# Top-k attention: the reciprocal of the totals and the token's share, made by GpSimd in place of VectorE

## What was changed

GpSimd makes the inverse of the totals as a power with the exponent -1, from a constant tile of -1 that it fills once, and multiplies it by the token's mask. Both steps stand between the kept weights and the diagonal of the same tile. VectorE's `shares`, with its two instructions and its wait, goes. GpSimd also waits once, ahead of the first group, for the masks.

```diff
@@ -1585,7 +1585,7 @@
             scores_sb, left, exps, kept = ([cut(HEADS3 * KEYS).rearrange("p (h k) -> p h k", h=HEADS3) for _ in range(2)] for _ in range(4))
             best = [cut(HEADS3 * 32).rearrange("p (h r e) -> p h r e", h=HEADS3, r=4) for _ in range(2)]
             minus_max, total, share = ([cut(HEADS3) for _ in range(2)] for _ in range(3))
-            inverse, here_p = cut(HEADS3), cut(1)
+            inverse, minus_one, here_p = cut(HEADS3), cut(HEADS3), cut(1)
             best_exps = [[cut(32) for _ in range(HEADS3)] for _ in range(2)]
             diagonal = cut(HEADS3 * P).rearrange("p (h s) -> p h s", h=HEADS3)
             mixT = [cut(P, K1) for _ in range(2)]
@@ -1601,9 +1601,9 @@
             kept_ok, share_ok, diag_ok, m_made, m_ok = (sig(k) for k in (
                 "kept_ready", "share_ready", "diagonal_ready", "mixT_made", "mixT_ready"))
             f_made, f_ok, film_used, xf_ok, xf_steps = (sig(k) for k in ("film_made", "film_ready", "film_used", "xf_ready", "xf_steps"))
-            wv_steps, topk, shift_ok, bias_in, film_steps = (sig(k) for k in (
-                "wv_steps", "topk_steps", "shift_ready", "film_bias_in", "film_steps"))
-            ones_ok, taken_ok = sig("mixT_ones"), sig("taken_ready")
+            wv_steps, inverse_set, shift_ok, bias_in, film_steps = (sig(k) for k in (
+                "wv_steps", "minus_one_set", "shift_ready", "film_bias_in", "film_steps"))
+            ones_ok, taken_ok, inverse_ok3 = sig("mixT_ones"), sig("taken_ready"), sig("inverse3_ready")
             fine, TF = sig("search_steps"), 8 * HEADS3
             with nc.Block() as block:
                 @block.sync
@@ -1788,19 +1788,13 @@
                         dve.wait_ge(*s_made(g * G))
                         dve.tensor_copy(kT, banks[1][:, 0:GK]).then_inc(k_ok.sem, 1)
 
-                    def shares(chain, n):
-                        u = n % 2
-                        dve.wait_ge(*total_ok(n + 1))
-                        chain.then(dve.reciprocal(inverse, total[u]))
-                        dve.tensor_scalar(share[u], inverse, quarter_mask[:, n:n + 1], None, ALU.mult).then_inc(share_ok.sem, 1)
-
                     def searched(n, r, h):
                         return fine(TF * n + 8 * r + h + 1)
 
                     def replaced(n, r, h):
                         return fine(TF * n + 8 * r + 4 + h + 1)
 
-                    def tile(chain, n):
+                    def tile(n):
                         g, j, u = n // G, n % G, n % 2
                         dve.wait_ge(*s_ok(n + 1))
                         for r in range(4):
@@ -1815,8 +1809,6 @@
                                 src = left if r else scores_sb
                                 dve.wait_ge(*searched(n, r, h))
                                 dve.match_replace(left[u][:, h, :], best[u][:, h, r, :], src[u][:, h, :], TAKEN).then_inc(fine.sem, 1)
-                            if r == 0 and n:
-                                shares(chain, n - 1)
                             if r == 1 and j == 2 and g + 1 < NG:
                                 keys(g + 1)
 
@@ -1830,11 +1822,8 @@
                     dve.scalar_tensor_tensor(out=text_shift, in0=all_mean[:], scalar=-1.0, in1=all_rstd[:], op0=ALU.mult, op1=ALU.mult)
                     dve.scalar_tensor_tensor(out=shift, in0=all_mean[:], scalar=-1.0, in1=rstd, op0=ALU.mult, op1=ALU.mult).then_inc(shift_ok.sem, 1)
                     dve.wait_ge(*shift_ok(1))
-                    chain = Chain(dve, topk)
                     for n in range(B):
-                        tile(chain, n)
-                    shares(chain, B - 1)
-                    topk.close(chain.n)
+                        tile(n)
 
                 @block.gpsimd
                 def _(pool):
@@ -1868,6 +1857,10 @@
                             pool.tensor_scalar(flat(left[u]), flat(left[u]), TAKEN, None, ALU.is_equal).then_inc(taken_ok.sem, 1)
                             pool.wait_ge(*taken_ok(n + 1))
                             pool.tensor_tensor(flat(kept[u]), flat(left[u]), flat(exps[u]), ALU.mult).then_inc(kept_ok.sem, 1)
+                            pool.wait_ge(*total_ok(n + 1))
+                            pool.tensor_tensor(inverse, total[u], minus_one, ALU.pow).then_inc(inverse_ok3.sem, 1)
+                            pool.wait_ge(*inverse_ok3(n + 1))
+                            pool.tensor_tensor(share[u], inverse, quarter_mask[:, bass.ds(n, 1)].to_broadcast([P, HEADS3]), ALU.mult).then_inc(share_ok.sem, 1)
                             pool.wait_ge(*share_ok(n + 1))
                             pool.wait_ge(*m_made(n))
                             pool.tensor_tensor(diagonal, ident[:].unsqueeze(1).to_broadcast([P, HEADS3, P]), wide(share[u], P),
@@ -1881,18 +1874,21 @@
 
                     pool.wait_ge(*spread_ok(1))
                     pool.tensor_tensor(rstd, all_spread[:], minus_half[:, 0:1].to_broadcast([P, B]), ALU.pow).then_inc(rstd_ok.sem, 1)
+                    pool.memset(minus_one, -1.0).then_inc(inverse_set.sem, 1)
+                    pool.wait_ge(*inverse_set(1))
+                    pool.wait_ge(*shift_ok(1))
                     group(0, first=True)
                     with pool.Fori(1, NG) as g:
                         group(g)
                     modulate(NG - 1, G - 1)
             for s in (ctx_ok, q_made, k_made, q_ok, k_ok, xf_ok, xf_steps, xn_ok):
                 s.close(NG)
-            for s in (spread_ok, rstd_ok, shift_ok, ones_ok):
+            for s in (spread_ok, rstd_ok, shift_ok, ones_ok, inverse_set):
                 s.close(1)
             fine.close(TF * B)
             wv_steps.close(4)
             bias_in.close(32)
-            for s in (v_made, v_ok, s_made, s_ok, neg_ok, exp_ok, total_ok, taken_ok, kept_ok, share_ok, diag_ok,
+            for s in (v_made, v_ok, s_made, s_ok, neg_ok, exp_ok, total_ok, taken_ok, kept_ok, share_ok, inverse_ok3, diag_ok,
                       m_made, m_ok, f_made, f_ok, film_used, film_steps):
                 s.close(B)
 
```

## The program it belongs to

```python
def _L3_xattn_ref(...):                       # H = 4 heads, K_TOP = 32
    scores = einsum('bthd,bghd->bhtg', Q, K) / sqrt(DH)
    scores = where(vision_mask[:, None, None, :], scores, -inf)
    topv, topi = lax.top_k(scores, K_TOP)
    probs = softmax(topv, axis=-1)
    attn = zeros_like(scores).at[bi, hi, ti, topi].set(probs)
    attn_mean = attn.mean(axis=1)
    c_t = einsum('btg,bgd->btd', attn_mean, V) * text_mask[..., None]
    x = layernorm(x_text, g_norm_in, b_norm_in)
    scale_in, shift_in = split(c_t @ W_film_in + b_film_in, 2, axis=-1)
    x = x * (1.0 + mod_gate * scale_in) + mod_gate * shift_in
    ...
```

## Baseline

| what | value |
|---|---|
| time, median of 3 runs | 2841.48 us (2839.08 to 2844.82) |
| profiled execution, its own time | 2840.43 us |
| profiled execution, span | 2838.7 us |
| VectorE busy over the span | 1540.6 us (54%) |
| GpSimd busy over the span | 1224.5 us (43%) |
| ScalarE busy over the span | 1035.8 us (36%) |
| TensorE busy over the span | 2449.6 us (86%) |

### Its profile

How to read it: one execution, slowest core, us unless ns; L and a number is a source line. 1 busy time by engine, 2 the same in 40 slices (tenths; PEclk the granted TensorE clock), 3 DMA queues, 4 the chain that set the end, 5 groups by cost and what they waited for, 6 DMA issues and landing times. The chain is left out here.

```text
span 2838.7 us, 37986 instructions
## 1 busy us (share of the span) xinstructions
PE 2449.6 (86%) x10966; PEld 1411.7 (50%) x10966; DVE 1540.6 (54%) x3871; ACT 1035.8 (36%) x2115; POOL 1224.5 (43%) x1144
## 2 busy tenths in 40 slices
PE   4998799999999978886989996999999966666685
PEld 3887444444444445554447875444444433334533
DVE  5897322222222279995348885232222269994375
ACT  2555222222222246652235552222222246663061
POOL 4870244444444465551450001444444456663331
PEclk9999699999999989996999996999999987776595
DMA  7000000000000030000310000111111100002201
GB/s 188 1 2 0 22 25 26 26 26 26 26 23 26 15 95 1 0 0 2 89 30 1 0 0 3 44 34 33 30 33 33 30 1 1 0 0 60 59 0 30
DMA packets 67331, 73.88 MB, mean 26 GB/s; under 512 B 13809, under 2 KB 40187, under 8 KB 67227
## 3 DMA queue, kind: packets, MB, share of 16 engines
q1 hardware_dynamic: 59012, 64.89, 8.2%
q10 hardware_dynamic: 8191, 7.91, 1.1%
q0 software_dynamic: 48, 0.13, 0.0%
HBM read 70.29 MB, written 2.62 MB: 26 GB/s over the span
## 5 line engine op out<-in xcount | busy, mean ns | idle before, releaser
L1463 POOL TENSOR_TENSOR big_b<-big_b 128x512 f32<-128x512 f32 x288 | 363.6, 1267 | 463.8 <-PE psum L1365 334.1
L1441 DVE TENSOR_TENSOR big_b<-big_b,psum 128x512 f32<-128x512 f32 x296 | 203.5, 688 | 555.7 <-PE psum L1381 531.8
L1415 ACT ACTIVATE big_b<-psum 128x512 f32<-128x512 f32 x296 | 176.8, 597 | 572.4 <-PE psum L1379 571.8
L1463 POOL TENSOR_TENSOR big_a<-big_a 128x512 f32<-128x512 f32 x192 | 242.6, 1267 | 310.3 <-PE psum L1365 237.7
L1441 DVE TENSOR_TENSOR big_a<-big_a,psum 128x512 f32<-128x512 f32 x200 | 137.5, 687 | 374.8 <-PE psum L1381 362.7
L1365 PE MATMUL psum<-big_b,big_a 128*128 128x512 f32 x512 | 262.6, 595 | 3.7 <-POOL big_b L1463 3.7
L1379 PE MATMUL psum<-xnT,big_a 128*128 (+1 forms) x512 | 262.4, 594 | 1.0 <-DVE big_b L1335 1.0
L1381 PE MATMUL psum<-xnT,big_a 128*128 (+1 forms) x512 | 262.4, 594 | 0.0
L1415 ACT ACTIVATE big_a<-psum 128x512 f32<-128x512 f32 x200 | 119.4, 597 | 387.6 <-PE psum L1379 386.9
L525 POOL TENSOR_TENSOR all_rstd<-all_spread,minus_half 128x4 f32<-128x4 f32 x64 | 65.7, 1074 | 382.6 <-DVE all_spread L487 382.6
L1365 PE MATMUL psum<-big_a,big_b 128*128 128x512 f32 x400 | 205.3, 595 | 3.8 <-POOL big_a L1463 3.5
(11 more groups left out here) (343 smaller groups left out, 4664.0 us busy)
## 6 DMA issues: line engine op xcount, KB each, us to landing
big_b<-expert_weights SPq DMA_DIRECT2D x64, 256.0 KB, 3.1
big_a<-expert_weights SPq DMA_DIRECT2D x64, 256.0 KB, 3.2
big_b<-expert_weights SPq DMA_DIRECT2D x64, 128.0 KB, 3.1
big_a<-kernel_pad SPq DMA_DIRECT2D x8, 1024.0 KB, 9.9
big_a<-in_L_ffn_w_gate_dram ACTq DMA_DIRECT2D x1, 2048.0 KB, 10.2
big_a<-in_L_ffn_w_up_dram ACTq DMA_DIRECT2D x1, 2048.0 KB, 15.3
out_dram<-x SPq DMA_DIRECT2D x8, 256.0 KB, 2.3
big_a<-in_L_ffn_down_w_dram SPq DMA_DIRECT2D x1, 1536.0 KB, 6.9
```

The costliest lines, as they stand in the source:

```text
L1415: act.activation(acted[c % 2], gate_bank[c % 2][:, :], ACT.Silu).then_inc(silu_ok.sem, 1)
L1441: dve.tensor_tensor(product[c % 2], acted[c % 2], up_bank[c % 2][:, :], ALU.mult).then_inc(prod_ok.sem, 1)
L1463: ins = pool.tensor_tensor(hidden[c % 3], product[c % 2], weight[k % RING], ALU.mult)
```

## Measured

New time over old: 0.9965, so close to no change.

The kernel with the change took 2830.45 us (median of 6 runs, 2829.7 to 2832.49), against 2840.28 us before on the same chip (6 runs). The ratio is 0.9965, with a 95% interval from 0.9953 to 0.9978: faster by 9.8 us, where 24 us had been forecast. The measured time lies just inside the range given, 0.55 us from its slow end.

The account below looks back on a forecast made before the run. GpSimd was taken to bound the top-k stage at 7.5 us a tile (5.37 + 1.5 + 0.64). Winning 31 x 0.8 = 25 us, less about 1 us at the last tile, gave 2841.5 - 24 = 2817 us, range 2803 to 2831.

Parts of the forecast that it names:

- What VectorE sheds: Top-k stage: moving reciprocal and share takes 1.34 us a tile from VectorE, leaving 6.98 us of its 8.32 us.
- What GpSimd gains: Between kept weights and diagonal: power 1.07 us, share 0.20 us, two handoffs at 0.1 us each, 1.5 us in all.
- GpSimd's whole work on a tile: Top-k stage: 5.37 us of present work, 1.5 us added and 0.64 us for the group's text, 7.5 us.
- the bound passes to GpSimd: Top-k stage: GpSimd's 7.5 us a tile exceeds VectorE's 6.98 us, so only 0.8 of 1.34 us is won.
- A ring was named: Diagonal over matmul and totals back to power: adding 1.2 us would make a tile 8.7 us, the time about 2853 us.
- That GpSimd's added work sets the pace by itself: Follow-up rival, top-k stage: with the reciprocal back on VectorE, 1.2 us a tile returns until VectorE binds, 2806 to 2812 us.

## Review

### Why the forecast had the direction right and the size wrong

The main cause, outright: the change took 1.34 us a tile from VectorE and put 1.5 us on GpSimd, ahead of the diagonal. VectorE's queue then ran ahead to its copy of the next group's keys, which TensorE makes late, behind its product with that diagonal, and stood there; GpSimd stood behind VectorE's search in turn. A tile fell from 8.44 to 8.05 us and not to the 7.5 us forecast. With VectorE's copy of the next group's keys moved two search rounds later, and nothing else changed, a tile took 7.59 us and the kernel 2816.63 us: 0.9902 of the kernel before, where the change alone gives 0.9965. The difference is what the wait behind that copy costs: 0.6% or about 18 us by the ratios, 14 us by the tile times ((8.05 - 7.59) x 31).

Point by point:

- **What VectorE sheds** was forecast as 1.34 us a tile, leaving 6.98 us of search. Right: after the change a round starts every 1.74 us, and four make about 6.98 us.
- **What GpSimd gains** was forecast as 1.5 us a tile. Right: from the start of the power (1.04 us) over the share (0.20 us) to the diagonal it is 1.49 us.
- **GpSimd's whole work on a tile** was forecast as 7.5 us. Right in size: with TensorE kept busy by matmuls that nobody needs, GpSimd ran twenty tiles on end without waiting for a search, at 7.36 us each.
- **The step that failed** was the next one: that the larger of two engines' work is what a tile takes, "so the bound passes to GpSimd". It put the waits in VectorE's queue at nothing and gave no reason, since none was shown before the change. A tile took 8.05 us, more than either engine's work, and of the 0.8 us a tile that were to be won, 0.39 were. GpSimd waited some 22 us after its first tile, 14.6 of them for VectorE's search, while VectorE waited 16.2 us for the next group's keys and 10.5 us for scores. A group of four tiles on VectorE is 4 x 6.98 + 0.66 = 28.6 us of work; with the 2.71 and 1.94 us of waits seen in one group it is 33.2 us, and GpSimd's start to start over four tiles there, from 2424.32 to 2457.67, is 33.35 us.
- **Where the waits come from.** TensorE makes the next group's keys behind its product with the diagonal of the group's first tile. Diagonal to keys took 8.3 us, and its first three matmul blocks (the product, the next values, the film product) took 2.03, 1.92 and 1.91 us at a granted clock of 0.50, the lower of the clock's two levels, 1.2 GHz of 2.4. With the granted clock of the stage brought from 0.76 to 0.97 of full speed, by added matmuls alone, they took 1.14, 1.02 and 1.02 us, VectorE's wait for keys fell from 16.2 to 6.1 us, and the kernel took 2816.22 us (0.9901 of before). Before the change the clock was no better, 0.74 over the same stretch, but VectorE came to the copy late enough to find the keys made, 0.4 to 1.7 us before each of its seven copies: the slow ring was hidden behind VectorE's 8.4 us a tile. The change brings VectorE to the copy two times 1.34 us earlier after the search of the group's first tile, and starts the diagonal 4.31 us after a tile's first GpSimd instruction, where it was 2.94 us.
- **A ring was named** in the forecast, as the way to a slower time, but through totals and power. That one never closed: GpSimd did not wait before the power in any tile. The ring that cost the gain runs through the keys and the scores into VectorE's queue.
- **That GpSimd's added work sets the pace by itself** is refuted: with the reciprocal back on VectorE and only the share left on GpSimd, GpSimd had 1.2 us a tile less to do, yet a tile still took (2562.4 - 2324.9)/31 = 7.66 us, and GpSimd's idle time ahead of its tiles rose from 30.0 to 53.6 us. But its work is a link of the ring, as it stands ahead of the diagonal: VectorE's wait for the keys fell from 16.2 to 8.5 us, and the kernel took 2821.62 us, 0.9919 of before. So half of the change won more than the whole.
- **Luck.** The time fell inside the range, 0.55 us from its end, because the range was wide (14 us either way) and not because the forecast knew of the wait.

Two cures of different kinds, a later copy at an even lower clock (0.72) and a higher clock with the copy left in place, give the same time within the intervals. So neither the clock nor the place of the copy costs the gain by itself; it takes the two together. What is left after the late copy is about 0.2 us a tile above GpSimd's 7.36. In the trace it shows as waits for ScalarE's instructions. Normalising the next text later on ScalarE as well moved these waits and not the time (2817.47 us), so their cause stays open.

The run with the higher clock also gives some back behind the stage. Its last tile starts 4.4 us earlier on GpSimd than with the late copy (2555.9 against 2560.3), but three of the four blocks of matmuls that turn the text round then run slow, 3.77 us against 1.98, while with the change alone one does. From the start of the first block to the start of the last it is 13.9 us against 10.2.

### What to carry to other kernels

When work leaves the engine that sets the pace, the new pace is not the larger of the two engines' sums until every wait in the relieved engine's queue has been asked: who makes this, when, and was it ready only because we came late? A queue that had no idle time can hide a ring that is shorter than its own period, as VectorE's did here; look there for instructions that belong to the next group (here one copy of 0.66 us) and place them as late as their readers allow. And a ring through TensorE should be reckoned at the clock that its matmuls have at that place, as their rows show it (2.03 us here against 1.11 elsewhere in the stage), not at the best one.

### What the runs showed of the hardware

A 128x4 tensor_scalar on VectorE took 1.22 us in the kernel before beside GpSimd's tensor_tensor, and 0.37 us in the last tile, beside GpSimd's tensor_scalar:

```profile
2453.02 1.20 POOL L1870 TENSOR_TENSOR big_a<-big_a 128x480 f32<-128x480 f32 x1
```

```profile
2586.64 0.37 DVE L1795 TENSOR_SCALAR big_a<-big_a 128x4 f32<-128x4 f32 x1
```

The long one started at 2453.02 like the GpSimd instruction and ended with it, at 2454.24 and 2454.22. In all of the first 31 tiles it ended 0.02 or 0.03 us after that instruction, also in the four where it started 0.11 to 0.15 us after it and took 1.08 to 1.11 us. So some 0.85 us of the 1.34 us that the change took from VectorE were, by these rows, a wait for GpSimd and no work. The Trainium skill, "SBUF — State Buffer", section "SBUF: two separate sides", says that GpSimd and certain VectorE instructions lock a pair of ports from each other for a whole instruction. The long instruction agrees; the short one, which ran while GpSimd was inside a tensor_scalar from 2586.41 to 2587.82, does not show a lock.

TensorE's granted clock was 0.76 in this stage after the change, and 0.97 with matmuls added whose results nobody uses. The Trainium skill, "TensorE: Matmul & The Clock Gate", section "What's actually happening", says that "the default state is throttled, and activity releases the throttle". The traces agree.
